# Routing weights of a two-stage FFN: spread over partitions by a bf16 matmul instead of a DMA broadcast

**Trace summary.** One profiled execution on the slowest core, in us unless ns is written; L12 is line 12 of the kernel. 1 busy time (PEld: TensorE's weight loads), 2 busy tenths in 40 slices (PEclk: granted clock), 3 DMA queues, 4 the chain that ended last, 5 costly groups with the idle time before them and its releaser, 6 DMA issues.

```text
span 1663.5 us, 21345 instructions
## 1 busy us (share of the span) xinstructions
PE 1404.0 (84%) x7226; PEld 1033.1 (62%) x7226; DVE 1172.5 (70%) x2629; ACT 513.2 (31%) x999; POOL 533.9 (32%) x447
## 2 busy tenths in 40 slices
PE   2887886595999999976888878878878599999998
PEld 2884545595899999952333333333323489999996
DVE  3786763585577776532998899999999557777753
ACT  2203444200222222223545445455353022222221
POOL 1150000001000000002788788888899100000000
PEclk9998997797899999986998989989998799999998
DMA  5550000553333333301332222323222233333330
GB/s 154 205 185 1 1 0 1 203 206 102 103 103 103 103 103 103 102 1 46 84 101 79 78 91 78 98 70 93 93 96 73 98 108 109 109 109 109 109 109 13
DMA packets 93162, 155.11 MB, mean 93 GB/s; under 512 B 11703, under 2 KB 21374, under 8 KB 92926
## 3 DMA queue, kind: packets, MB, share of 16 engines
q1 hardware_dynamic: 93054, 153.76, 28.5%
HBM read 150.31 MB, written 3.41 MB: 92 GB/s over the span
## 4 chain that ended last, share of the span: by engine, by line
PE 68%; DVE 16%; issue 8%; POOL 3%; ACT 2%; DMA 2%; DVEq 0%; POOLq 0%; SPq 0%; ACTq 0%
PE bank L1080 21%; PE bank L1198 7%; PE bank L1083 7%; PE bank L942 5%; PE bank L1142 3%; PE bank L973 2%; PE bank L1040 2%; DVE xe L1557 2%; DVE hs L1557 2%; DVE both L1549 2%; PE bank L1025 2%; POOL both L598 2%; PE bank L1092 2%; PE bank L1022 2%; PE bank L982 2%
## 5 line engine op out<-in xcount | busy, mean ns | idle before, releaser
L1080 PE MATMUL bank<-wqkv_sb,xe 128*128 128x192 f32 x2048 | 370.5, 334 | 10.0 <-DVE xe L1493 9.8
L1080 PEld LDWEIGHTS bank<-wqkv_sb,xe 128*128 128x128 f32 x2048 | 340.1, 194 | 21.4 <-DVE xe L1493 15.0
L1198 PE MATMUL bank<-both,ident 128*128 128x512 f32 x512 | 267.4, 650 | 17.3 <-DVE both L1549 16.4
L566 POOL TENSOR_TENSOR rstd<-ve,half_neg 128x4 f32<-128x4 f32 x32 | 37.6, 1173 | 734.0 <-DVE ve L1251 734.0
L843 ACT ACTIVATE bank<-dt,A 128x512 f32<-128x512 f32 x256 | 172.7, 685 | 169.6 <-DVE xe L1557 92.8
L1198 PEld LDWEIGHTS bank<-both,ident 128*128 128x128 f32 x512 | 105.0, 212 | 151.2 <-issue 108.3
L598 POOL TENSOR_TENSOR both<-du,prob 128x512 f32<-128x512 f32 x128 | 161.1, 1271 | 36.0 <-DVE xe L1557 19.8
L598 POOL TENSOR_TENSOR both<-du,prT 128x512 f32<-128x512 f32 x128 | 160.8, 1271 | 17.0 <-DVE hs L1557 12.5
L1557 DVE TENSOR_TENSOR_SCAN hs<-bank,both 128x512 f32<-128x512 f32 x128 | 153.7, 1212 | 0.0
L1557 DVE TENSOR_TENSOR_SCAN xe<-bank,both 128x512 f32<-128x512 f32 x128 | 152.8, 1210 | 0.3 <-issue 0.3
L942 PE MATMUL bank<-exp_sb,xe 128*128 128x128 f32 x1024 | 128.1, 283 | 27.1 <-DVE xe L1376 26.5
(11 more groups left out here) (261 smaller groups left out, 2011.4 us busy)
## 6 DMA issues: line engine op xcount, KB each, us to landing
dt<-w_rows SPq DMA_DIRECT2D x128, 256.0 KB, 4.2
du<-w_rows SPq DMA_DIRECT2D x128, 256.0 KB, 5.2
prob<-bc_dram SPq DMA_DIRECT2D x64, 256.0 KB, 3.3
prT<-bc_dram SPq DMA_DIRECT2D x64, 256.0 KB, 3.3
dt<-g_dram SPq DMA_DIRECT2D x32, 256.0 KB, 5.6
du<-g_dram SPq DMA_DIRECT2D x32, 256.0 KB, 6.7
g<-g_dram SPq DMA_DIRECT2D x32, 256.0 KB, 6.5
u<-g_dram SPq DMA_DIRECT2D x32, 256.0 KB, 6.4
```

Source lines behind the costliest of these rows:

```text
L566: pool.tensor_tensor(rstd[:], ve[:], half_neg[:, 0:NT], ALU.pow).then_inc(ln_rstd, 1)
L1080: m = pe.matmul(bank[4 + j // 2][:, (j % 2) * 3 * HD:(j % 2 + 1) * 3 * HD], x_e, wqkv_sb[:, e, :], start=(e == 0 and j % 2 == 0), stop=(e ...
L1198: pe.matmul(bank[4 + k % NH][:], ident[:], hc[k % HRING], start=False, stop=(SUM_RANK[k] == sums_of(k // UNITS, k % NH))).then_inc(hc_used, 1)
```

**Old kernel.**

| what | value |
|---|---|
| time, median of 3 (lowest to highest) | 1669.51 us (1665.65 to 1674.77) |
| profiled execution: time, span | 1665.65 us, 1663.5 us |
| busy share PE, DVE, ACT, POOL | 84%, 70%, 31%, 32% |
| mean granted TensorE clock | 0.92 |
| chain that ended last: PE, DVE, issue, DMA | 68%, 16%, 8%, 2% |
| unit matmuls of both FFN layers (L942) | 128.1 us busy, x1024 |
| layer 0, first multiply, last residual add starts | 41.01 us, 120.61 us |
| layer 2, first multiply, last residual add starts | 303.80 us, 376.67 us |
| granted clock 75 to 107 us and 308 to 378 us | 1.00 (2.4 GHz) |
| granted clock 290 to 304 us, 304 to 308 us | 0.50 (1.2 GHz), 0.51 |
| chain: memset of w3 (L537) starts, pick copies (L1233), first statistics | 3.24 us (0.43 us long), 3.96 us, 6.98 us |
| chain: unit matmuls of layer 0 in 75.16 to 106.74 us | 136 + 32 + 88 records |

**Task.**

```python
x = x + 0.5 * _L0_ffn_ref(_layernorm(x, axis=-1), gate_w, expert_w)

def _L0_ffn_ref(x, gate_w, expert_w):          # TOP_K = 2, NUM_EXPERTS = 8
    xf = x.reshape(Bb * Tt, C)
    logits = xf @ gate_w.T
    w, sel = jax.lax.top_k(logits, TOP_K)
    w = jax.nn.softmax(w, axis=1)
    w_full = w_full.at[jnp.arange(n)[:, None], sel].add(w)
    expert_out = jnp.einsum('nc,edc->ned', xf, expert_w)
    out = jnp.einsum('ne,ned->nd', w_full, expert_out)
    return out.reshape(Bb, Tt, C)
```

**Change tried.** The store to DRAM and the 128 broadcast DMAs of the FFN layers go. VectorE splits the weights of a group in three bf16 parts (`gw3`, five operations more), TensorE transposes them sequence by sequence (four transposes of bf16 each), and ScalarE copies each result to `gwT[b]` (96 x 512 bf16). In the unit loop TensorE issues `spread(u + 2)` ahead of `unit(u)`: one bf16 matmul of `pick` with `gwT[b]`, 512 columns, into bank 2 or 3. VectorE's multiply reads its weight from that bank. `spread(u)` waits for multiply u - 2. The memset that VectorE's first work waits for is now that of `gw3` (128 x 1536 bf16) and no longer that of `w3` (128 x 384 bf16), which moves later.

```diff
@@ SyncE: gone
-            def ffn(r):
-                for n in range(r * FFN, (r + 1) * FFN):
...
-                    sp.dma_start(gwide[n % GSLOTS], g_dram[b, e:e + 1, :].to_broadcast([P, L])).then_inc(gwide_in[n % GSLOTS], 16)
-            ffn(0)
-            ffn(1)
@@ GpSimd
-            pool.memset(w3[:], 0.0).then_inc(set_pool, 1)
+            pool.memset(gw3[:], 0.0).then_inc(set_pool, 1)
@@ ScalarE
-                    act.wait_ge(gT_ps, seen(2 * r + G + 1))
-                    act.wait_ge(g_out, 16 * GROUP * (2 * r + G))
-                    act.activation(grows[:], bank[1][:, 0:P], ACT.Copy).then_inc(gT_sb, 1)
-                    yield
+                    for s in range(GROUP):
+                        b = GROUP * G + s
+                        act.wait_ge(wT_ps, seen(r * NB + b + 1))
+                        act.activation(gwT[b][:], bank[1][0:W3, 0:L // 2].bitcast(BF16), ACT.Copy).then_inc(wT_sb, 1)
+                        yield
@@ TensorE
                     pe.wait_ge(gw3_made, seen(2 * r + G + 1))
-                    pe.transpose(bank[1][:, 0:P], gwts[:].rearrange("p k e -> p (k e)"), ident[:]).then_inc(gT_ps, 1)
-                    yield
+                    for s in range(GROUP):
+                        b = GROUP * G + s
+                        if s:
+                            pe.wait_ge(wT_sb, seen(r * NB + b))
+                        rows = bank[1][0:W3, 0:L // 2].bitcast(BF16)
+                        for j in range(NT):
+                            m = pe.transpose(rows[:, j * P:(j + 1) * P], gw3[:, NT * s + j, :], identb[:])
+                        m.then_inc(wT_ps, 1)
+                        yield
...
+                def spread(u):
+                    b, e = divmod(u, E1)
+                    if e == 0:
+                        pe.wait_ge(wT_sb, seen(r * NB + b + 1))
+                    if u > 1:
+                        pe.wait_ge(xe_made, seen(base + u - 1))
+                    pe.matmul(bank[2 + u % 2][:], pick[:, e, :], gwT[b][:], start=True, stop=True).then_inc(bc_ps, 1)
...
-                steps = ffn_clock(front, (7, 8, 9, 10, 11, 12, 20), *([(prep(), HALF, (5, 9))] if layer == 0 else []))
+                steps = ffn_clock(front, (7, 8, 9, 10, 11, 12, 23, 24, 25, 26), *([(prep(), HALF, (5, 9))] if layer == 0 else []))
                 for u in FFN_CLOCK:
+                    if u == 0:
+                        for k in range(AHEAD):
+                            spread(k)
                     if 0 <= u < FFN:
+                        if u + AHEAD < FFN:
+                            spread(u + AHEAD)
                         unit(u)
                     due(steps, u)
@@ VectorE
-                    dve.tensor_tensor(gwts[:], gwts[:], goh2[:], ALU.add).then_inc(gw3_made, 1)
-                    yield
+                    link(dve.tensor_tensor(gwts[:], gwts[:], goh2[:], ALU.add))
+                    yield
+                    dve.wait_ge(wT_ps, seen(r * NB + GROUP * G))
+                    link(dve.tensor_copy(gw3[:, :, 0:E1], gwts[:]))
+                    link(dve.tensor_tensor(grem[:], gwts[:], gw3[:, :, 0:E1], ALU.subtract))
+                    link(dve.tensor_copy(gw3[:, :, 32:32 + E1], grem[:]))
+                    yield
+                    link(dve.tensor_tensor(grem[:], grem[:], gw3[:, :, 32:32 + E1], ALU.subtract))
+                    dve.tensor_copy(gw3[:, :, 64:64 + E1], grem[:]).then_inc(gw3_made, 1)
+                    yield
...
-                        dve.wait_ge(gwide_in[n % GSLOTS], 16 * (n // GSLOTS + 1))
-                        dve.wait_ge(xe_used, seen(n + 1 - RING))
-                        dve.tensor_tensor(xe[u % RING][:], gxT[b], gwide[n % GSLOTS], ALU.mult).then_inc(xe_made, 1)
+                        dve.wait_ge(bc_ps, seen(base + u + 1))
+                        dve.wait_ge(xe_used, seen(base + u + 1 - RING))
+                        dve.tensor_tensor(xe[u % RING][:], gxT[b], bank[2 + u % 2][:], ALU.mult).then_inc(xe_made, 1)
```

More of the change, by code:

```diff
@@ L83 @@
 SLOTS = 8
-GSLOTS = 16
 LOOK = 5
@@ L281, in macaron @@
         glg, geq, gpos, goh1, goh2, gwts, grem = (sb(n, [P, GT, E1]) for n in ("glg", "geq", "gpos", "goh1", "goh2", "gwts", "grem"))
-        grows = sb("grows", [P, P])
+        gw3 = sb("gw3", [P, GT, W3], BF16)
         xe = [sb(f"xe{i}", [P, L]) for i in range(RING)]
@@ L329, in macaron @@
         rows_sb = [t[0:E2, :] for t in (th, thr)]
-        gwide = [t[:, h, :] for t in dt_ + du + g2 + u2 for h in range(NH)]
-        g_dram = nc.dram_tensor("g_dram", [2 * NB, E1, L], F32).ap()
         bc_dram = nc.dram_tensor("bc_dram", [NB, 2 * NS, L], F32).ap()
@@ L337, in macaron @@
         bias_rest, bias_part, bias_own = (t[0:3, 0:P + DI] for t in (az, ez, lz))
+        gwT = wT3 + [t[0:W3, h, :].bitcast(BF16)[:, 0:L] for t in g2 for h in range(NH)] + [dt_[0][0:W3, 0, :].bitcast(BF16)[:, 0:L]]
         taps = both[:, 8:10, :]
@@ L354, in macaron @@
         rows_out = plain("rows_out")
-        g_out = plain("g_out")
-        gwide_in = [plain(f"gwide_in{i}") for i in range(GSLOTS)]
-        gT_ps, gT_sb = sem("gT_ps"), sem("gT_sb")
         bc_out = plain("bc_out")
@@ L545, in rest_of_constants @@
                                      allow_small_or_imprecise_dtypes=True))
-                for m in (xpad[:, 0:1], xpad[:, L + 1:L + 4], bc3[:]):
+                for m in (xpad[:, 0:1], xpad[:, L + 1:L + 4], w3[:], bc3[:]):
                     chain.link(pool.memset(m, 0.0))
@@ L709, in prep @@
                     yield
-                steps = ffn_clock(front, (6, 7, 8, 9, 10, 11, 17, 21), *([(prep(), HALF, (4, 10))] if layer == 0 else []))
+                steps = ffn_clock(front, (6, 7, 8, 9, 10, 11, 17, 23, 24, 25, 26), *([(prep(), HALF, (4, 10))] if layer == 0 else []))
                 for u in FFN_CLOCK:
@@ L748, in front @@
                     yield
-                    act.wait_ge(wT_ps, seen(n + 1))
-                    act.wait_ge(bc_ps, seen(PAIRS * max(0, n - 2)))
+                    act.wait_ge(wT_ps, seen(2 * NB + n + 1))
+                    act.wait_ge(bc_ps, seen(2 * FFN + PAIRS * max(0, n - 2)))
                     act.activation(wT3[b % 3][:], bank[1][0:W3, 0:L // 2].bitcast(BF16), ACT.Copy).then_inc(wT_sb, 1)
@@ L902, in front @@
                     else:
-                        pe.wait_ge(gT_sb, seen(2 * r + G))
+                        pe.wait_ge(wT_sb, seen(r * NB + GROUP * G))
                     scored(0)
@@ L913, in front @@
                     yield
+                    if layer == 0 and G == 0:
+                        pe.wait_ge(set_dve, 1)
                     pe.wait_ge(gw3_made, seen(2 * r + G + 1))
-                    pe.transpose(bank[1][:, 0:P], gwts[:].rearrange("p k e -> p (k e)"), ident[:]).then_inc(gT_ps, 1)
-                    yield
+                    for s in range(GROUP):
[7 more added lines that the diff above has]
+                        yield
                 def prep():
@@ L921, in prep @@
                     pe.matmul(bank[0][:, 0:P], wv_sb[:], wo_sb[:], start=True, stop=True).then_inc(set_pe, 1)
-                    pe.wait_ge(gT_sb, seen(2))
+                    pe.wait_ge(wT_sb, seen(NB))
                     pe.wait_ge(set_dve, 3)
@@ L995, in front @@
                     g = layer * NB + b
-                    pe.wait_ge(wT_sb, seen(n))
+                    pe.wait_ge(wT_sb, seen(2 * NB + n))
                     xT(g, ps=1)
                     yield
-                    logits(g, n, b % 2, simn, E2)
+                    logits(g, 2 * NB + n, b % 2, simn, E2)
                     yield
@@ L1331, in front @@
                     yield
-                    dve.wait_ge(gT_ps, seen(2 * r + G))
                     dve.tensor_tensor(gwts[:], goh1[:], over16(gden[:]), ALU.mult)
                     link(dve.tensor_tensor(goh2[:], goh2[:], over16(gm2[:]), ALU.mult))
-                    dve.tensor_tensor(gwts[:], gwts[:], goh2[:], ALU.add).then_inc(gw3_made, 1)
+                    link(dve.tensor_tensor(gwts[:], gwts[:], goh2[:], ALU.add))
[7 more added lines that the diff above has]
+                    dve.tensor_copy(gw3[:, :, 64:64 + E1], grem[:]).then_inc(gw3_made, 1)
                     yield
@@ L1365, in residual @@
                     dve.scalar_tensor_tensor(seq(b), bank[7 - b % 2][:], 0.5, seq(b), ALU.mult, ALU.add).then_inc(acc_used, 1)
-                steps = ffn_clock(front, (0, 1, 2, 3, 4, 6, 13, 14, 15, 16, 19, 20), *([(prep(), HALF, (1, 2, 7, 13, 19))] if layer == 0 else []))
+                steps = ffn_clock(front, (0, 1, 2, 3, 4, 6, 13, 14, 15, 16, 19, 20, 21, 22), *([(prep(), HALF, (1, 2, 7, 13, 19))] if layer == 0 else []))
                 for u in FFN_CLOCK:
@@ L1372, in ffn @@
                             dve.wait_ge(xT_sb, seen(layer * NB + b + 1))
-                        n = base + u
-                        dve.wait_ge(gwide_in[n % GSLOTS], 16 * (n // GSLOTS + 1))
-                        dve.wait_ge(xe_used, seen(n + 1 - RING))
```

(8 more changed lines are left out.)

**Estimate beforehand.** TensorE was taken to bound the FFN units; 16 + 2.5 + 6 + 1.3 - 3 gave +22.8 us, with a little taken off for spreads falling into TensorE's waits: 1691 us, range 1681 to 1700 us.

**After the run.** The edit cost 0.76% of the run time.

| | before | after |
|---|---|---|
| time, median | 1669.51 us | 1682.97 us (7 runs, 1678.16 to 1689.12) |
| ratio, 95% interval | | 1.0076 [1.0056, 1.0094], +12.7 us (9.3 to 15.7) |
| profiled execution: time, span | 1665.65, 1663.5 us | 1677.74, 1675.6 us |
| mean granted clock | 0.92 | 0.922 |
| first statistics (bn_stats) of layer 0 | 6.90 us | 7.86 us |

The change makes the kernel slower by 0.76%. Lines of the page after follow (columns as before: busy us, mean ns | idle before, releaser). The code moved: L940 is the unit's matmul, L932 the spread, L1386 the multiply.

A forecast was written before the change was run, and what follows sets the result against it.

The forecast's parts named there:

- the cost of running two ahead: FFN unit loop: multiplies two units ahead of the matmuls instead of four cost about 1.4 us a layer before VectorE's top-two chain.
- the end of layer 0: Last 13 units of layer 0: multiplies may fall from 1.16 to 0.69 us; units come out even at 1.11 us each.
- A spread costs 0.21 us: FFN units bound by TensorE: each added spread costs 0.21 us, +16 us for 75 units.
- The rival that I had named: FFN units: the spread hides in TensorE's gaps and weight loads, which gives about 1662 us.
- About 12 units beside the scoring: FFN units where TensorE also scores the second group: the spreads add 2.5 us over about 12 units.
- Split and transposes of the second group: FFN layers, second group: the extra transposes and split operations cost about 1.5 us a layer.
- The larger memset: Start of the kernel: the memset, four times 0.43 us, delays VectorE by about 1.3 us.
- The start saves 2 us and 1 us: Before the first multiply: dropping the trip through DRAM saves 2 us in layer 0 and 1 us in layer 2.

**Why the prediction was right in direction and high by nine microseconds.**

**The main cause.** The kernel is slower because TensorE paces the FFN units, and the change puts one more matmul into each of them. A unit of four f32 matmuls took 0.893 us, with the spread 1.111 us. The spread alone, put into the old kernel and read by nobody, makes the same 1.111 us and costs 15.2 us (interval 11.7 to 18.7); with each spread of the new kernel issued twice, a unit takes 1.327 us and the kernel 33.9 us more than before. The broadcasts that went away had cost the loop nothing: between 338 and 376 us of the old kernel DMA engines were busy for 63% of the time, and TensorE for all of it, which the windows view of the old kernel shows (window, its length, then busy us of PE, PEld, DVE, ACT, POOL, then clock, DMA share, GB/s):

```profile
107.00:121.00 14.00, 11.97 (x88) 10.39 (x88) 12.75 (x12) 0.00 (x0) 11.08 (x11) 1.00 0.00 1
...
338.00:376.00 38.00, 38.00 (x340) 38.00 (x341) 30.88 (x47) 0.20 (x1) 0.00 (x0) 1.00 0.63 224
```

I forecast 1691 us, from a sum of +22.8 us; the measured ratio is worth +12.7 us, and the traces show +15.4 us in the two FFN layers. The time fell near the lower end of the range of 1681 to 1700 us. The mechanism and its largest term held; two steps did not, the cost of running two ahead (2.8 us too much) and the end of layer 0 (2.1 us too much). Term by term:

- **A spread costs 0.21 us, read from the last pairs of layer 5, on 75 units: +16 us.** Right. 0.218 us was measured. The rival that I had named, a spread that hides in TensorE's gaps and weight loads, with about 1662 us in all, falls with this. Units 21 to 52 of layer 0 and 21 to 61 of layer 2 grew by 7.8 and 9.9 us, of which 1.3 us each are split and transposes, so the spreads there cost 15.2 us. An identical pattern of instructions elsewhere in the same trace was the best price list. What no row had told: making the spread narrow does not take the price away, as with 8 columns in place of 512 it still cost 0.11 us a unit. The Trainium skill, page "TensorE: Matmul & The Clock Gate", section "LDWEIGHTS (loading the stationary operand)", gives P / 1.2 ns for a load of P columns, by which 107 ns is an estimate for 128 columns; the trace has 0.10 us for the spread's load. The same page, section "Back-to-back issue gap", gives about 131 ns for a matmul of 512 columns in a sustained stream and about 216 ns for an isolated one; here, in the middle of a stream, the first cost 0.218 us and a second one 0.215 us, so the lower figure did not hold, and the measurement decides.
- **About 12 units beside the scoring cost 2.5 us.** Too high. Units 8 to 14 grew by 0.74 and 0.88 us, 1.6 us in all. By the starts of the units three or four of the six in each layer grew by about 0.22 us, the others by less, and one became 0.12 us shorter.
- **The multiplies run two ahead in place of four, 1.4 us a layer.** This step was wrong: 0.02 us. Between units 14 and 21 both kernels take 9.27 and 9.29 us. The lead was worth nothing before, as VectorE spent it waiting for the scores. These are the first operations of the top-two chain, in the timeline of the kernel before and of the kernel after:

```profile
326.96 0.29 DVE L1310 COPY glg<-bank 128x128 f32<-128x128 f32 x1 [6.17 <-PE bank L891]
```

```profile
331.46 0.29 DVE L1313 COPY glg<-bank 128x128 f32<-128x128 f32 x1 [2.92 <-PE bank L872]
```

The old VectorE stood idle for 6.17 us, the new one for 2.92 us plus short waits for spreads, and both began the chain when TensorE had the scores. With the spreads of layer 2 issued four units ahead in place of two, the same units took 9.36 us.
- **Split and transposes of the second group, 1.5 us a layer.** 1.3 us a layer: units 21 to 29 grew by 2.94 us with the change and by 1.64 us with the spread alone.
- **The larger memset, +1.3 us.** It took 1.39 us in place of 0.43 us; VectorE's first statistics came 0.96 us later.
- **The start saves 2 us and 1 us.** Measured 1.3 and 1.6 us: the sum of 3 us was right, its halves were not.
- **The end of layer 0 comes out even.** This step missed by 2.1 us, in favour of the change. I took the last 13 units at about 1.11 us each before and after, from a mean of 1.16 us over the last four multiplies in the trace before; but nine of them, units 52 to 61, had taken 1.32 us each, 11.88 us together, and now take 10.00 us. In the kernel before, the multiplies ran up to 1.48 us there beside GpSimd's work, and TensorE waited for them:

```profile
112.96 1.16 PE L942 MATMUL bank<-exp_sb,xe 128*128 128x128 f32 x8 [0.24 <-DVE xe L1376]
113.34 0.90 POOL L630 TENSOR_TENSOR az<-az,bias 3x384 f32<-3x384 f32 x1
113.43 1.37 DVE L1376 TENSOR_TENSOR xe<-both,g 128x512 f32<-128x512 f32 x1
```

In the kernel after, each takes 0.69 us:

```profile
118.54 0.69 DVE L1386 TENSOR_TENSOR xe<-both,bank 128x512 f32<-128x512 f32 x1 [0.43 <-PE bank L932]
118.93 0.82 POOL L611 TENSOR_TENSOR ez<-bias,ident 3x384 f32<-3x384 bf16 x1
```

It is tempting to credit the 1.88 us to the shorter multiply, and the runs speak against that. In the old kernel with a spread that nobody reads, the multiplies keep both inputs in SBUF, and twelve of them again took 0.82 to 1.48 us; yet the same nine units took 10.08 us. By that trace the slower units of TensorE gave VectorE a lead: its multiply ended 1.9 us before the matmuls of unit 52 began, in place of 0.1 us in the old kernel, and the slow multiplies used up this lead instead of holding TensorE. In the 16 us around these units TensorE stood idle for multiplies for 0.3 us in that run and for 4.8 us in the old kernel. The new kernel is ahead of it by only 0.08 us in these units, and by 0.25 us between unit 61 and the last residual add, which took 3.12 us in both kernels with slow multiplies and 2.87 us in the new one. That run kept its multiplies up to four units ahead; what slow multiplies would cost with the new kernel's two is not shown by any run.

What made the multiplies slow is a separate matter. The windows row of 107 to 121 us above has a DMA share of 0.00, so this was no DMA traffic. With the weight in PSUM none of the 64 multiplies of layer 0 took over 0.69 us. This is the rule of the Trainium skill, page "SBUF — State Buffer", section "Who interferes with whom": a VectorE instruction with two SBUF inputs contends with a GpSimd instruction that reads SBUF, one with at most one SBUF input, outside VectorE's 2-port modes, does not. The traces agree: 1.37 us and 0.69 us in the lines above.

So 15.2 + 1.6 + 2.6 + 1.0 - 2.9 - 2.1 gives 15.4 us, what the FFN layers show.

**The other 3 us.** The layers that the change does not touch were 3.3 us shorter in the execution profiled after. 2.9 us of them are the scan layer's, here by windows of the kernel before, of the kernel after, and of the one with the spreads of layer 2 four units ahead:

```profile
787.00:1290.00 503.00, 419.54 (x1039) 177.89 (x1038) 465.01 (x603) 247.47 (x389) 430.12 (x350) 0.91 0.28 85
```

```profile
802.00:1302.00 500.00, 417.52 (x1039) 175.74 (x1038) 466.05 (x604) 247.31 (x389) 430.07 (x350) 0.91 0.29 86
```

```profile
808.00:1305.00 497.00, 412.32 (x1038) 174.25 (x1036) 466.90 (x601) 247.38 (x389) 430.69 (x350) 0.92 0.29 86
```

In six profiled executions this same code took 502.5 us (before), 499.6 (after), 504.1 (old kernel with the unread spread), 499.0 (spread of 8 columns), 497.0 (each spread twice) and 497.0 us (four units ahead). The extra sits in two or three of its eight sequences (68.0 us in place of 64.8, the longest one in the kernel before). The granted clock was at half for 94 us of the layer in the kernel before and for 81 us in the two shortest, but for only 85 us in the longest, so the low clock alone does not order them. The cause of this difference stays open. Neither do the runs settle whether the two longest, both with the FFN broadcasts, are more than chance.

**What to carry to other kernels.**

Before a DMA is replaced by a matmul, look at which engine the stretch waits for: a broadcast that lands early costs nothing, and a matmul on the pacing engine costs its full share in every unit; the one of 8 columns still cost half of it here. The price is best read where the same sequence already runs in the same trace. A long wait of another engine for the new matmul (49 us here) is not the loss; and a lead of an engine over the pacing one is only worth something if it is not spent on another wait before it is needed. Where a stretch gets faster, a run that leaves the supposed reason out shows whether it was the reason: the slow multiplies at the end of layer 0 stopped costing time as soon as TensorE was slower, and before they were made short.

**What the runs showed of the hardware.**

- A bf16 matmul of 96x8, set into a queue of f32 matmuls that is never empty, cost 0.11 us a unit; one of 96x512 cost 0.218 us, a second one with the same weights 0.215 us.
- VectorE's f32 multiply of 128x512 took 0.69 us from SBUF and PSUM at any time, but from two SBUF tiles up to 1.48 us beside GpSimd operations on only 3 partitions. GpSimd gained too: its last 18 operations of layer 0 took 18.9 us before, 19.5 us in the old kernel with the unread spread, and 13.3 us after.
